# A post-norm decoder layer with shared and routed experts: four upward blocks of the shared network ahead of the token counts, the finishing pieces laid out anew over the last shared chunk, and its four sums signalled one by one

## The diff under test

In chunk 0 TensorE does upward blocks 0, 1 and 2, then the token counts, then upward block 3; it waits until VectorE has taken the counts and goes on with the downward blocks, each followed by the upward block four further. VectorE does products 0 to 3 at four places in its picking of the experts. In the last chunk the finishing pieces of chunks 1 and 2 and the additions of the experts to chunk 3 stand at other blocks, none behind products 6 and 7; each of the last four sums has its own signal. The last chunk's moments, square root, normalisation and store go by halves of two tiles.

```diff
-FINISH = {(NCH - 2, 4 + part): (0, part) for part in range(TOPK + 2)}
-FINISH.update({(NCH - 1, 4 * n + part): (1 + n, part) for n in range(2) for part in range(TOPK + 2)})
+FINISH = {(NCH - 2, 4 + part): ((0, part),) for part in range(TOPK + 2)}
+FINISH.update({(NCH - 1, 0): ((1, 0), (1, 1)), (NCH - 1, 1): ((1, 2),), (NCH - 1, 2): ((1, 3), (2, 0)),
+               (NCH - 1, 3): ((2, 1), (2, 2)), (NCH - 1, 4): ((2, 3), (3, 0)), (NCH - 1, 5): ((3, 1),)})
+HALF = TPC // 2
...
+        acc_ready, last_var, last_std, last_rstd = map(sem, ("acc_ready", "last_var", "last_std", "last_rstd"))
+        EARLY_HIDDEN = 4
...
-            for n in range(NCH):
-                sync.wait_ge(n3.normed, TPC * (n + 1))
-                sync.dma_start(out_v[:, TPC * n:TPC * (n + 1), :], rows[:, TPC * n:TPC * (n + 1), :]).then_inc(out_stored, 16)
-            sync.wait_ge(out_stored, 16 * NCH)
+            for t0, t1 in [(TPC * n, TPC * (n + 1)) for n in range(NCH - 1)] + [(NT - TPC, NT - HALF), (NT - HALF, NT)]:
+                sync.wait_ge(n3.normed, t1)
+                sync.dma_start(out_v[:, t0:t1, :], rows[:, t0:t1, :]).then_inc(out_stored, 16)
+            sync.wait_ge(out_stored, 16 * (NCH + 1))
...
-                    chunk, part = FINISH.get((n, h), (0, 0))
-                    if part == TOPK + 1:
-                        norm(n3, chunk)
+                    for chunk, part in FINISH.get((n, h), ()):
+                        if part == TOPK + 1:
+                            norm(n3, chunk)
...
-            norm(n3, NCH - 1)
+            n = NCH - 1
+            act.wait_ge(n3.rstd_ready, n)
+            for half in range(2):
+                tiles = slice(HALF * half, HALF * (half + 1))
+                act.wait_ge(last_var, half + 1)
+                act.activation(std[:, n % 2, tiles], mean_var[:, n % 2, tiles, 1], ACT.Sqrt, bias=eps_s[:]).then_inc(last_std, 1)
...
+            hs = FH // P
+
+            def shared_hidden(n, h):
+                pe.wait_ge(hid_done, hs * n + max(0, h - 1))
+                for w, ws in enumerate((sw1_s, sw2_s)):
+                    for k in range(KD):
+                        mm = pe.matmul(PS[:, 2 * (h % 2) + w, :], ws[:, k, h * P:(h + 1) * P],
+                                       feat_b[:, k, bass.ds(n * CH, CH)], start=(k == 0), stop=(k == KD - 1))
+                    mm.then_inc(hid_ready, 1)
+
+            def shared_down(n, h):
+                pe.wait_ge(hid_done, hs * n + h + 1)
+                if h == 0:
+                    pe.wait_ge(acc_taken, TPC * n)
+                for u in range(TPC):
+                    mm = pe.matmul(PS[:, 4 + u, 0:D], hidT[:, h % 4, u * P:(u + 1) * P], sw3_s[:, h, :],
+                                   start=(h == 0), stop=(h == hs - 1))
+                    if h == hs - 1 and u < TPC - 1:
+                        mm.then_inc(acc_ready, 1)
+                mm.then_inc(down_done, 1)
+
+            def first_chunk():
+
+                for h in range(EARLY_HIDDEN - 1):
+                    shared_hidden(0, h)
+                count_tokens()
+                shared_hidden(0, EARLY_HIDDEN - 1)
+                pe.wait_ge(counts_taken, 1)
+                for h in range(hs):
+                    shared_down(0, h)
+                    if h + EARLY_HIDDEN < hs:
+                        shared_hidden(0, h + EARLY_HIDDEN)
+
             def shared_chunk(n):
-                hs = FH // P
                 for h in range(hs + 1):
-                    if h == 1 and isinstance(n, int) and n == 0:
-
-                        count_tokens()
                     if h < hs:
-
-                        pe.wait_ge(hid_done, hs * n + max(0, h - 1))
-                        for w, ws in enumerate((sw1_s, sw2_s)):
-                            for k in range(KD):
-                                mm = pe.matmul(PS[:, 2 * (h % 2) + w, :], ws[:, k, h * P:(h + 1) * P],
-                                               feat_b[:, k, bass.ds(n * CH, CH)], start=(k == 0), stop=(k == KD - 1))
-                            mm.then_inc(hid_ready, 1)
-                    if h == 1 and isinstance(n, int) and n == 0:
-                        pe.wait_ge(counts_taken, 1)
+                        shared_hidden(n, h)
                     if h:
-                        pe.wait_ge(hid_done, hs * n + h)
-                        if h == 1:
-                            pe.wait_ge(acc_taken, TPC * n)
-                        for u in range(TPC):
-                            mm = pe.matmul(PS[:, 4 + u, 0:D], hidT[:, (h - 1) % 4, u * P:(u + 1) * P], sw3_s[:, h - 1, :],
-                                           start=(h == 1), stop=(h == hs))
-                        mm.then_inc(down_done, 1)
-
+                        shared_down(n, h - 1)
 
             pe.wait_ge(shared_w_in, 48)
-            for n in range(NCH // 2):
+            first_chunk()
+            for n in range(1, NCH // 2):
                 shared_chunk(n)
...
+            hs = FH // P
+
+            def shared_product(n, h):
+                v.wait_ge(hid_ready, 2 * hs * n + 2 * h + 2)
+                v.wait_ge(sil_done, hs * n + h + 1)
+
+                v.wait_ge(down_done, hs * n + max(0, h - 3))
+                v.tensor_tensor(hidT[:, h % 4, :], sil[:, h % 2, :], PS[:, 2 * (h % 2) + 1, :], ALU.mult).then_inc(hid_done, 1)
+
...
                     routed()
                     v.scalar_tensor_tensor(select, by_token(onehot[:, k]), LOWEST, select, ALU.mult, ALU.add).then_inc(route_step, 1)
                     steps += 1
+                    shared_product(0, 0)
             routed()
             v.tensor_tensor(picked, onehot[:, 0], onehot[:, 1], ALU.add).then_inc(counted, 1)
-
+            shared_product(0, 1)
...
             steps += 1
             routed()
             v.sem_inc(counts_taken, 1)
+            shared_product(0, 2)
             v.scalar_tensor_tensor(work, experts[:, 2, :, None].to_broadcast([P, NE, NT]), float(P), work,
                                    ALU.mult, ALU.add).then_inc(route_step, 1)
             steps += 1
...
             routed()
             v.tensor_copy(slots_u[:], slots_f).then_inc(slots_ready, 1)
-
-            def shared_chunk(n, between=lambda h: None):
-                hs = FH // P
-                for h in range(hs):
-                    v.wait_ge(hid_ready, 2 * hs * n + 2 * h + 2)
-                    v.wait_ge(sil_done, hs * n + h + 1)
-
-                    v.wait_ge(down_done, hs * n + max(0, h - 3))
-                    v.tensor_tensor(hidT[:, h % 4, :], sil[:, h % 2, :], PS[:, 2 * (h % 2) + 1, :], ALU.mult).then_inc(hid_done, 1)
+            shared_product(0, 3)
+
+            def shared_chunk(n, between=lambda h: None, first=0):
+                for h in range(first, hs):
+                    shared_product(n, h)
                     between(h)
-                v.wait_ge(down_done, hs * (n + 1))
                 if isinstance(n, int) and n == NCH - 1:
                     return
+                v.wait_ge(down_done, hs * (n + 1))
...
             def late_routing(h):
                 nonlocal steps
-                if h == 2:
+                if h == EARLY_HIDDEN:
...
-                if h == 4:
+                if h == EARLY_HIDDEN + 2:
...
             for n in range(NCH // 2):
-                shared_chunk(n, late_routing if n == 0 else lambda h: None)
+                if n:
+                    shared_chunk(n)
+                else:
+                    shared_chunk(n, late_routing, EARLY_HIDDEN)
             routed()
...
             def finish(n, part):
+                if n == NCH - 1:
+
+                    v.wait_ge(final_step, (TPC + 1) * n + TPC * part)
+                    add_experts(n, part, final_step)
+                    return
                 if part == 0:
                     v.wait_ge(acc_taken, TPC * (n + 1))
                     chunk = rows[:, TPC * n:TPC * (n + 1), :]
@@ -1683,23 +1722,45 @@
                     normalise(n3, n)
...
             def between(n, h):
-                if (n, h) in FINISH:
-                    finish(*FINISH[n, h])
-                k = h - (FH // P - TOPK)
-                if n == NCH - 1 and k >= 0:
-
-                    v.wait_ge(final_step, (TPC + 1) * n + TPC * k)
-                    add_experts(n, k, final_step)
+                for chunk, part in FINISH.get((n, h), ()):
+                    finish(chunk, part)
 
             for n in range(NCH // 2, NCH):
                 shared_chunk(n, lambda h: between(n, h))
             n = NCH - 1
             v.wait_ge(final_step, (TPC + 1) * n + TPC * TOPK)
-            for u in range(TPC):
-                row = rows[:, TPC * n + u, :]
-                v.tensor_tensor(row, PS[:, 4 + u, 0:D], row, ALU.add).then_inc(n3.added, 1)
-            moments(n3, n)
-            normalise(n3, n)
+
+            def last_moments(half):
+                for u in range(HALF * half, HALF * (half + 1)):
+                    row = rows[:, TPC * n + u, :]
+                    if u < TPC - 1:
```

(27 more changed lines are left out.)

## The computation

```
def _swiglu(x, w1, w2, w3):
    return silu(x @ w1) * (x @ w2) @ w3
shared_out = _swiglu(x, shared_w1, shared_w2, shared_w3)      # 256 -> 1024 -> 256
scores = sigmoid(x @ router_w)                                # 16 experts
_, top_idx = top_k(scores + expert_bias, 2)
gates = sum(one_hot(top_idx, 16) * top_scores)
routed_out = sum over experts of _swiglu(xf, w1, w2, w3) * g[:, None]   # 256 -> 256 -> 256
x = layernorm(x + shared_out + routed_out)
```

## The kernel as it stood

| | |
|---|---|
| time, median of 3 runs | 857.85 us (855.32 to 859.39) |
| the profiled execution | 856.15 us, span 854.4 us |
| busy: PE, DVE, ACT, POOL | 759.0, 460.7, 292.9, 169.8 us |
| granted TensorE clock, mean of the span | 0.951 |
| granted clock, 518 to 523 / 523 to 531 / 531 to 538 / 538 to 545 / 545 to 612 us | 0.50 / 0.68 / 1.00 / 0.76 / 1.00 |
| VectorE takes the counts (L1543 to L1563) | 531.47 to 534.0 us |
| scatter by GpSimd (L603, x32) | issued from 537.2 to 576.7 us, landing 2.4 us later |
| first routed expert tile on TensorE (L1139) | 616.92 us |
| gather by GpSimd (L610, x32) | issued from 764.5 to 803.5 us |
| last store (L493) | issued at 851.1 us, 2.9 us to its landing |

### Profiler output for the unedited kernel

One profiled execution on the slowest core, in us unless ns is written; L12 is line 12 of the kernel. 1 busy time (PEld: TensorE's weight loads), 2 busy tenths in 40 slices (PEclk: granted clock), 3 DMA queues, 4 the chain that ended last, 5 costly groups with the idle time before them and its releaser, 6 DMA issues.

```text
span 854.4 us, 12615 instructions
## 1 busy us (share of the span) xinstructions
PE 759.0 (89%) x4025; PEld 390.4 (46%) x4051; DVE 460.7 (54%) x947; ACT 292.9 (34%) x453; POOL 169.8 (20%) x206
## 2 busy tenths in 40 slices
PE   4967658998998998979898998899999999989995
PEld 2633123333333333435571175465566666655563
DVE  1646748788888788244563585321133333332556
ACT  1522025555655554661115823011122222211221
POOL 5422011212112112231201200670000000017500
PEclk8999679999999999999977997999999999999998
DMA  9472930634724710300000079620022222223301
GB/s 270 135 149 93 198 67 3 111 48 68 112 38 74 109 41 0 76 1 0 2 5 4 2 262 348 208 105 25 12 76 86 87 86 86 86 65 103 102 25 49
DMA packets 75837, 72.96 MB, mean 85 GB/s; under 512 B 32063, under 2 KB 69772, under 8 KB 74252
## 3 DMA queue, kind: packets, MB, share of 16 engines
q1 hardware_dynamic: 67804, 59.70, 28.4%
q0 software_dynamic: 3072, 8.39, 3.1%
q10 hardware_dynamic: 4920, 4.35, 2.5%
HBM read 47.05 MB, written 25.03 MB: 84 GB/s over the span
## 4 chain that ended last, share of the span: by engine, by line
PE 73%; DVE 14%; issue 4%; ACT 4%; DMA 3%; SPq 1%; POOL 0%; another core or an unknown queue 0%; DVEq 0%; ACTq 0%
PE PS L1107 13%; PE PS L1149 10%; PE PS L858 8%; PE PS L797 7%; DVE tops L1277 7%; PE PS L1117 6%; PE PS L1168 5%; PE PS L844 5%; PE PS L985 3%; PE PS L1048 3%; PE PS L816 2%; PE PS L1001 2%; PE PS L945 2%; ACT region_r L718 2%; PE PS L1139 1%
## 5 line engine op out<-in xcount | busy, mean ns | idle before, releaser
L1277 DVE TENSOR_REDUCE tops<-PS 128x1 f32<-128x512 f32 (+3 forms) x304 | 185.5, 654 | 50.2 <-PE PS L802 31.4
L671 ACT ACTIVATE region_r<-PS 128x1024 f32<-128x1024 f32 (+2 forms) x192 | 145.8, 809 | 126.8 <-PE PS L844 125.4
L797 PE MATMUL PS<-region_r 96*128 96x512 bf16 (+3 forms) x384 | 114.0, 343 | 28.1 <-DVE tops L1277 21.5
L1107 PE MATMUL PS<-feat_b,region_s 128*128 128x512 f32 (+1 forms) x256 | 118.4, 609 | 0.8 <-DVE region_m L1639 0.8
L844 PE MATMUL PS<-region_r 128*128 128x512 bf16 (+3 forms) x362 | 84.1, 325 | 13.9 <-DMA region_r<-region_r 11.8
L797 PEld LDWEIGHTS PS<-region_r 96*128 96x128 bf16 x384 | 34.0, 99 | 131.6 <-DVE tops L1277 115.1
L1149 PE MATMUL PS<-region_r,region_m 128*128 x188 | 88.7, 594 | 0.4 <-ACT region_m L744 0.4
L858 PE MATMUL PS<-region_r 128*32 128x512 f32 (+3 forms) x768 | 81.4, 498 | 0.1
L548 POOL TENSOR_SCALAR_AFFINE_SELECT region_r<-region_r 128x512 f32<-128x512 f32 x64 | 40.7, 636 | 201.4 <-ACT region_r L671 201.3
L1587 DVE TENSOR_TENSOR region_w<-region_m,PS 128x512 f32<-128x512 f32 x32 | 21.9, 687 | 99.8 <-PE PS L1107 99.8
L1107 PEld LDWEIGHTS PS<-feat_b,region_s 128*128 128x128 f32 x256 | 50.1, 196 | 52.1 <-issue 50.5
(11 more groups left out here) (140 smaller groups left out, 856.2 us busy)
## 6 DMA issues: line engine op xcount, KB each, us to landing
region_r<-in_rw_dram SPq DMA_DIRECT2D x12, 1024.0 KB, 12.2
region_r<-q_parts_d SPq DMA_DIRECT2D x48, 128.0 KB, 4.8
region_r<-k_parts_d SPq DMA_DIRECT2D x48, 128.0 KB, 8.2
slots_x_d<-ntop SPq DMA_DIRECT2D x8, 768.0 KB, 10.6
region_m<-slots_x_d SPq DMA_DIRECT2D x47, 128.0 KB, 2.0
slots_y_d<-region_m SPq DMA_DIRECT2D x47, 128.0 KB, 1.7
q_parts_d<-region_m SPq DMA_DIRECT2D x8, 384.0 KB, 2.5
k_parts_d<-region_m SPq DMA_DIRECT2D x8, 384.0 KB, 2.6
```

What stands on the lines that cost most here:

```text
L671: act.activation(probs[:, st % A.slots, 2 * hp:2 * hp + 2, q0:CH], PS[:, 2 + 2 * hp:4 + 2 * hp, q0:CH], ACT.Exp, scale=SCALE).then_inc(s.e ...
L797: mm = pe.matmul(bank[:, a * w:(a + 1) * w], q_st[0:A.max_rows, p, h0 + a, i * P:(i + 1) * P], k_st[0:A.max_rows, p, h0 + a, kc * CH:kc * ...
L1107: mm = pe.matmul(PS[:, 2 * (h % 2) + w, :], ws[:, k, h * P:(h + 1) * P], feat_b[:, k, bass.ds(n * CH, CH)], start=(k == 0), stop=(k == KD ...
L1277: v.tensor_reduce(tops[:, h0:h0 + nh, i, kc], PS[:, bank0 + k % 2, 0:nh * w].rearrange("p (a w) -> p a w", a=nh), AX.X, ALU.max).then_inc( ...
```

## Timing with the edit

Run time went down by 1.0%.

The changed kernel takes 849.2 us (median of 6 runs, 846.04 to 851.98) against 858.4 us for the kernel before (6 runs, 854.75 to 859.83). The ratio is 0.9898, with a 95% interval of 0.9866 to 0.9931. The profiled execution took 846.04 us with a span of 844.3 us and a mean granted clock of 0.953.

What follows compares the result with a forecast made beforehand. TensorE was taken to bound the shared network, with the end hanging on VectorE behind the last sums. The terms summed as 857.85 - 6.3 - 1.8 = 849.75 us; the prediction was 849.7 us, range 846.0 to 853.3.

Steps and rivals of the forecast that it cites:

- 6.3 us less in the first shared chunk: First shared chunk: TensorE's blocks follow without the wait for the counts, so it ends at 567.7 instead of 574.0.
- 1.8 us less at the end: Kernel end: additions start 1.7 us sooner, a second reciprocal costs 0.2, the shorter last store gives 0.3 back.
- the cause that the prediction named for the longest wait: First shared chunk: TensorE's 2.80 us wait was put down to the counts being taken by VectorE.
- after the change TensorE waits no more in this chunk, and it takes 45.5 us: First shared chunk: VectorE takes the counts in about 2.6 us beside block 3, so TensorE runs on to 567.7.
- the slots come 6 us later, and nothing hangs on it: Behind the picking: slots about 6 us later, but the scatter has some 30 us to spare before the first expert tile.
- the crowded earlier blocks do not stop TensorE: Last chunk: fullest earlier block gets about 4.6 us of pieces; a product may come 3.43 us late before TensorE waits.
- the main term: Kernel end: first sum, signalled singly, is there at 844.3 with VectorE free, against 846.03 before; end 1.7 us sooner.
- Two small terms at the end: Last chunk by halves: a second reciprocal costs 0.2 us, and the shorter last store should give 0.3 back.

## Looking back

### Why the prediction was right

The forecast was 849.7 us, from 6.3 us less in the first shared chunk and 1.8 us less at the end; the median is 849.2 us. The gain was 9.2 us (858.4 to 849.2) against the 8.1 forecast; the profiles give the two stages 8.7 us (6.6 and 2.1). So the sum was right, but the cause that the prediction named for the longest wait was not.

**The main cause is the place of VectorE's products in the first shared chunk.** Before, VectorE did the product of upward block 0 only behind its whole slot arithmetic, from 536.88 us on. TensorE's program had the downward block of that product next: it stood idle for 2.80 us, until 537.67, 0.1 us behind the end of the product, and the two blocks behind ran partly at the lower clock, 3.03 and 4.06 us instead of 1.73 and 3.43, another 1.9 us. With the products moved up and TensorE's order left as it was, the chunk fell from 51.9 to 47.1 us, 4.8 of the 6.6 us gained, and that kernel, with the end as changed, took 851.5 us against 857.7. The other way round, with two upward blocks ahead of the counts and the products left behind the slots, the chunk grew to 54.8 us: TensorE came sooner to a wait that ended later, since the counts and the slots came later too, and it stood idle for 6.2 us. The rest, from 47.1 to 45.2 us, came from the further upward blocks ahead of the counts, which cover the time of VectorE's picks; three instead of four left 1.1 us of it undone.

**The cause of the 2.80 us wait was misread.** The prediction said that TensorE waits there for the counts to be taken, and that with a further upward block beside that work, which takes VectorE 2.6 us, it no longer waits. But VectorE had read the counts by 534.0 us, 0.9 us before TensorE came to the wait at 534.87. In the kernel with two upward blocks ahead of the counts and the products behind the slots, TensorE stood idle for 3.6 us after the last reading of the counts; with the products moved up and TensorE's order kept, it did not wait at all between the counts and the first downward block. The number came out right all the same, because the sum only adds up blocks without a wait, and the change moves the products up too; that part is luck. For the kernel with two upward blocks ahead and the products behind the slots the same argument gives a wait of 2.6 us and, as an estimate from the rows, a chunk of 48 to 50 us; it took 54.8. The gain in the chunk is nearly all a wait of 1.5 us ahead of the counts, the 2.8 us, and 1.9 us of slow clock; the first of these and the slow upward block (4.06 us) stand in the 6.3 us without being named.

The step "after the change TensorE waits no more in this chunk, and it takes 45.5 us" held as a number: it took 45.2 us, with no wait in the records, and 45.3 in both kernels in which only the end differed. The forecast kept 6.66 us for the first upward block; it took 6.53, since the granted clock rose from 0.50 to 1.00 a little sooner in it, and that is about half of the 0.3 us. The Trainium skill, page "TensorE: Matmul & The Clock Gate", section "Part 1: The HAM clock gate", names the two levels, 1.2 GHz when cold and 2.4 GHz when warm; the trace agrees, with 0.50 and 1.00 in the stretches that lie in one state. By its section "HAM oscillation — how this bites in real kernels" waits can bring the array back to the slow state and the work behind them pays; the trace agrees: the granted clock was 0.67 and 0.54 in the 4.4 us behind the 2.8 us wait, and 1.00 there once the wait was gone.

The step "the slots come 6 us later, and nothing hangs on it" held. Measured from the first upward matmul they came 5.7 us later (20.3 us instead of 14.6); the last scatter was issued at 580.9 us, landing 2.4 us later, and the first expert tile started at 608.9. That leaves 25.6 us and not the forecast 30, since the tile comes sooner as well. The first-chunk gain therefore passed undiminished: from the end of that chunk to the last product both kernels take 268.1 us.

The step "the crowded earlier blocks do not stop TensorE" held as well. The fullest one has 5.2 us of pieces and product, and no wait of TensorE appears in the last chunk.

At the end the main term was right. The first addition of the last sums came 1.65 us sooner, forecast 1.7. It needed both parts of the change, VectorE's finishing pieces moved to earlier blocks and each of the four sums signalled singly. With the sums signalled together the addition started 3.52 us behind the start of the last product, with the old pieces kept it started at 3.81, and with both parts at 2.23, against 3.88 before. The two conditions, VectorE free and the sum there, were fulfilled within 0.4 us of each other, so that taking away either one uncovered the other.

Two small terms at the end were mis-sized, in opposite directions. Going by halves was put at 0.2 us, and VectorE's work from the first addition to the last normalisation grew by 0.34 (5.03 to 5.37 us): besides the second reciprocal there are more short waits between its steps. The smaller last store was to give back 0.3 us and gave 0.76: from the end of the last normalisation to the end of the span it was 3.34 us before and is 2.58 now. The transfers show why (DMA issues of the last microseconds: number, KB each, median us to landing), before and after:

```profile
out_dram<-rows SPq DMA_DIRECT2D x1, 512.0 KB, 2.9
```
```profile
out_dram<-rows SPq DMA_DIRECT2D x2, 256.0 KB, 2.2
```

Half of the bytes lands 0.7 us sooner, at the same rate of some 350 GB/s while it moves. The Trainium skill, page "DMA: Bandwidth & Descriptors", section "Anatomy of one DMA — SWDGE (gpsimd) path", puts a transfer at a fixed part of about 2.0 us and one of bytes by 436 GB/s; by that page, as an estimate, halving 512 KB saves 0.6 us. That section is on GpSimd's path and these stores are issued by SyncE, yet the trace is near it, with 0.7.

For the kernel with two upward blocks ahead of the counts and the products behind the slots, 53 to 54 us were expected for the chunk and 54.8 measured. The expectation took the cost of the slow clock, 1.9 us behind a wait of 2.8, for that behind a wait of 6.2, where it was 3.2 us.

What stays open: the first-chunk change was not run by itself with the old end. With the end changed alone the ratio was 0.9988 (0.9964 to 1.0011), with the early products added 0.9934 (0.9908 to 0.9960), and with all of the change 0.9898 (0.9866 to 0.9931). The last two intervals overlap, the first two do not. The differences, as an estimate, are some 4.6 us for the products and 7.7 for the whole first-chunk part, in line with the 4.8 and 6.6 of the traces. The 2.1 us of the end have no timed ratio that separates them from nothing. Product 0 was not moved up without product 1.

### What to carry to other kernels

Where an engine waits in its own order for a short step of another engine, look at what that other engine has queued ahead of the step; moving two products of 0.7 us each up paid more here than putting further upward blocks ahead (4.8 and 1.9 us), and putting one ahead without moving the products made the chunk longer. A wait that the trace puts down to nothing is checked against what the other engine was doing as it ended, and not put down to the nearest step that the program waits for. Where two conditions end a wait within a fraction of a microsecond, change both or neither: here each alone was worth 0.07 and 0.36 us and both together 1.65. The last store of a kernel is worth splitting where its rows are ready in parts, since nothing hides the bytes of the last piece: here it gave 0.76 us, and going by halves cost 0.34.

### What the runs showed of the hardware

After the 2.8 us wait in the first chunk the granted clock fell both times that this order ran (0.67 and 0.54 in one trace, 0.63 and 0.80 over the next six microseconds in the other). After the 6.2 us wait, with two upward blocks ahead of the counts and the products behind the slots, it fell too (0.50 and 0.55). It did not fall after waits of 0.72 and 2.69 us ahead of the counts. In the two traces where it fell behind 2.8 us, a wait of 1.5 us lay 4.5 us before the longer one; whether this or the tenth of a microsecond made the difference was not tried.

ScalarE's load of the table for the last square root now stands behind the moments of the first half, where before it was done earlier, and no cost of it shows. It took 1.28 us while VectorE did the second half's additions and moments, and the first reciprocal started 0.14 us behind VectorE's last moments, as against 0.13 us in the kernel with the finishing pieces at their old places, which has no load there. The margin was small: the first half's square root ended at 839.7 us, and VectorE was free at 839.8.
